# The shared expert's down product after the next batch's transposes, in the first FFN's preparation

**Profiler page.** The page is one execution under the profiler, slowest core; times in us unless marked ns, Lnnn a source line. Parts: engine busy times, 40 slices in busy tenths (PEclk is TensorE's granted clock), DMA queues, the critical chain, the costliest instruction groups (busy, mean ns, idle before and its releaser), DMA issues.

```text
span 1130.3 us, 20999 instructions
## 1 busy us (share of the span) xinstructions
PE 970.1 (86%) x6008; PEld 866.2 (77%) x6008; DVE 800.2 (71%) x2461; ACT 642.0 (57%) x1219; POOL 545.6 (48%) x552
## 2 busy tenths in 40 slices
PE   2676579989999899999999999999998988799940
PEld 2556468988998777787878788878777888799940
DVE  6777868774568577798888888886766765455853
ACT  3222135555776678685768686867545555477720
POOL 1077754442177527770606060606043677777772
PEclk9787789999999999999999999999999999899985
DMA  9311222334355311110101010101212233433765
GB/s 372 118 47 49 81 85 84 97 108 150 116 161 160 94 37 46 46 46 2 37 3 37 3 36 3 36 4 36 60 34 65 81 96 86 125 110 111 232 196 186
DMA packets 65150, 98.24 MB, mean 87 GB/s; under 512 B 14000, under 2 KB 48432, under 8 KB 64368
## 3 DMA queue, kind: packets, MB, share of 16 engines
q1 hardware_dynamic: 47760, 61.34, 17.7%
q0 software_dynamic: 17280, 35.56, 10.0%
HBM read 51.36 MB, written 49.48 MB: 89 GB/s over the span
## 4 chain that ended last, share of the span: by engine, by line
PE 67%; DVE 13%; issue 7%; ACT 6%; POOL 2%; DMA 2%; SPq 2%; POOLq 0%; DVEq 0%; ACTq 0%
PE rp L509 5%; PE rp L510 4%; PE rp L511 4%; PE accs L509 4%; PE rp L623 4%; PE accs L511 4%; PE accs L510 4%; PE rp L625 4%; PE rp L624 4%; PE rp L567 3%; PE rp L568 3%; PE rp L613 3%; PE accs L641 3%; PE accs L640 3%; PE m L719 3%
## 5 line engine op out<-in xcount | busy, mean ns | idle before, releaser
L1364 POOL DMA_INDIRECT xs<-xn,idx x256 | 259.4, 1013 | 386.8 <-DVE idx L1111 284.1
L1409 POOL DMA_INDIRECT yg<-ys,row x128 | 131.9, 1030 | 113.2 <-DMA ys<-yo 66.8
L1388 POOL DMA_INDIRECT ys<-v_lf,ids x156 | 151.0, 968 | 64.4 <-issue 43.9
L1215 DVE TENSOR_TENSOR es_l<-rp,es_h 128x256 fp32r<-128x256 f32 x156 | 65.8, 422 | 121.1 <-ACT u L817 117.6
L898 ACT ACTIVATE ua<-rp 128x1024 f32<-128x1024 f32 x64 | 65.5, 1024 | 121.0 <-PE rp L511 119.7
L623 PE MATMUL rp<-wb,es_h 128*128 x312 | 115.8, 371 | 8.2 <-issue 6.8
L808 ACT ACTIVATE es_h<-rp 128x256 fp32r<-128x256 f32 x156 | 59.6, 383 | 96.8 <-PE rp L625 95.2
L509 PE MATMUL accs<-a_h,v_h 128*128 128x512 f32 x256 | 106.1, 414 | 6.4 <-DVE gate L1324 4.5
L511 PE MATMUL accs<-a_l,v_h 128*128 128x512 f32 x256 | 103.4, 404 | 0.0
L510 PE MATMUL accs<-a_h,v_l 128*128 128x512 f32 x256 | 102.9, 402 | 0.0
L625 PE MATMUL rp<-wb,es_h 128*128 x312 | 102.0, 327 | 0.0
(11 more groups left out here) (211 smaller groups left out, 2801.6 us busy)
## 6 DMA issues: line engine op xcount, KB each, us to landing
xld<-xs SPq DMA_DIRECT2D x78, 130.0 KB
xld<-xs SPq DMA_DIRECT2D x78, 128.0 KB
ys<-yo SPq DMA_DIRECT2D x78, 128.0 KB
yz<-ys SPq DMA_DIRECT2D x32, 256.0 KB, 4.6
X<-x SPq DMA_DIRECT2D x8, 512.0 KB, 16.5
xs<-xn,idx POOLq DMA_INDIRECT x256
out<-X SPq DMA_DIRECT2D x16, 256.0 KB, 3.3
ys<-v_lf,ids POOLq DMA_INDIRECT x156, 2.4
```

The source lines that it names most:

```text
L1364: gp.indirect_dma_start(out=xs[g.k], out_offset=at, in_=xn_tile(i, t, g.width), in_offset=None)\
L1388: gp.indirect_dma_start(out=ys[TILES[f][m][0].k], out_offset=at, in_=tile(leaving(m), k), in_offset=None)\
L1409: gp.indirect_dma_start(out=yg[:, at % 4, q, j, :], out_offset=None, in_=ys[g.k], in_offset=place)\
```

**Starting point.**

| what | value |
|---|---|
| median of 3 runs | 1132.05 us (1131.79 to 1133.72) |
| profiled execution | 1132.05 us, span 1130.3 us, granted TensorE clock 0.943 |
| TensorE busy | 970.1 us (86% of the span) |
| VectorE busy | 800.2 us (71%) |
| ScalarE busy | 642.0 us (57%) |
| GpSimd busy | 545.6 us (48%) |
| chain that ended last | TensorE 67%, VectorE 13%, issue 7%, ScalarE 6% |

**Computes.**

```python
x = L0_attn_x                                   # (8, 1024, 128), float32
x = x + 0.5 * ffn(layernorm(x))                 # the first FFN: where the change acts
x = x + attn(layernorm(x))
x = x + 0.5 * ffn(layernorm(x))

def ffn(x):                                     # D 128, H 176, E 8 experts, top 2
    scores = softmax(x @ gate_w.T)
    _, idx = top_k(scores + gate_b, 2)
    rw = ...                                    # the scores of the two chosen experts, 0 elsewhere
    h = silu((x @ w1 + b1) * (x @ w3 + b3))     # of every expert
    y = einsum('te,ted->td', rw, h @ w2 + b2)
    z = silu((x @ sw1 + sb1) * (x @ sw3 + sb3)) @ sw2 + sb2   # the shared expert
    return y + z
```

**Patch.** In the slot table of the first FFN's preparation `down` moves from slot 15 to slot 17, `residual` from 16 to 18, and the names stand in another order. On TensorE the down product of a batch now comes after both transposes of the next batch and directly ahead of its own `prefix`; on VectorE `residual` comes after both `split` stages of the next batch and directly ahead of its own `place`. The instructions themselves stay as they are.

```diff
 PREP = [
     dict(stats0=0, stats1=1, rstd=2, root=3, norm0=6, norm1=7, turn0=7, split0=8, turn1=8, split1=9, logits=10, third_a=10,
          third=11, shift=11, first_a=11, silu=12, times_a=12, rest=12, third_b=13, act_a=13, softmax=13, times_b=13,
-         act_b=14, order=14, rank=15, down=15, select=16, residual=16, prefix=17, place=18,
+         act_b=14, order=14, rank=15, select=16, down=17, prefix=17, residual=18, place=18,
          weights=19),
```

**Predicted.** Until the experts start, a chain across the engines was taken as the bound, afterwards a nearly full TensorE. Period gains of 0.7 and 1 to 2 us summed to about 4 to 6, capped near 5 by GpSimd: 1127.0 us, range 1122.0 to 1131.5.

**After the run.** Change in run time: -0.81%.

The changed kernel takes 1123.36 us (median of 4 runs, 1120.59 to 1124.66) against 1132.82 us, the median of the kernel before with a fourth run added: 9.46 us faster, ratio 0.9919 with a 95% interval of 0.9897 to 0.994.

What follows compares the result with a forecast made beforehand.

Steps and rivals of the forecast that it cites:

- The down product held up the next batch: Preparations: the next batch's splits would lie under the down product; logits start near 119.4 instead of 119.96 us.
- TensorE's clock: TensorE from down product into logits, third and first: without the 2.46 us gap, products should outrun the 0.82 to 0.84 clock.
- GpSimd's cap: Scatters of batches 0 to 3 could end at most about 5 us earlier; experts start after them, limiting the gain.
- The terms that were too small: Four preparation periods: 0.7 us gained in the one traced, 1 to 2 in the others, about 4 to 6 in sum.
- may add some: Beside the first expert tiles: fewer slow-clock products might add to the gain; no size given.
- The other way: Down product waits for `norm1`, `place` for the residual; without clock recovery about 1 us lost per period, 1136 us; slower: 0.08.

Runs made afterwards that it cites:

- the first filling: Kernel before, order untouched, with 28 to 68 idle products ahead of each down product and 12 to 24 ahead of each logits, batches 0 to 5: 1131.75 us.

**Why the prediction was right, and where it was too small.**

The kernel was forecast at 1127 us, faster, with a gain of 4 to 6 us; it took 1123.36 us, 9.46 us less than before.

- **The main cause** is a shorter chain of preparations. Before, VectorE did the residual, which waits for the down product, ahead of the next batch's splits, and the logits started 4.5 to 5.3 us behind the down product. Now the splits lie under the down product, and TensorE goes on without that gap. From batch 0's `times_a` (VectorE's step that closes a period) to batch 4's it takes 86.69 us instead of 93.88, 7.19 us less, and the sixth batch's `times_a` comes at 147.02 instead of 157.83 us. The chain that ended last goes through these preparations in both kernels, and in the changed kernel the saving shows in TensorE's products, which run faster behind the closed gap (6.92 of the 7.19 us, see the third point). Over eight kernels the profiled span moved with the sixth batch's `times_a` to within 2.2 us (in the changed kernel 10.81 us earlier, and the span 8.6 us shorter), with the first expert tile only to within 4.0 us. With idle products on TensorE ahead of the logits and the old order, the first expert tile came only 1.06 us earlier and the kernel took 1127.82 us instead of 1132.25.
- **The down product held up the next batch.** The prediction's step, that the splits would lie under the down product and the logits follow it without a gap, was right: 0.09 us from one to the other instead of 4.54 us, and a middle period of 20.7 to 22.0 us where 20.8 was reckoned. VectorE's order, the residual behind the splits, is what it takes. With TensorE's order of batches 0 to 3 put back and VectorE's kept, the kernel took 1121.85 us, and of its 7.19 us in the four periods 5.20 are logits that follow the down product sooner. With VectorE's put back and TensorE's kept, it took 1151.55 us, because the splits then stood behind a residual that waited 6.32 us for a later down product. The prediction named TensorE's order first; for batches 0 to 3 that part is not needed.
- **TensorE's clock** was forecast to recover for the products behind the closed gap, and it did: the third and first products took 0.39 to 0.40 us a row, but for the first of each batch (0.48 us), in all four of these periods, where before most took 0.63 us. This is where the changed kernel's time comes from. In the four periods the down product starts 18.47 us later in sum and the logits wait 18.72 us less, which is nearly even; the down products are 3.44 us shorter and the stretch from the logits to `times_a` is 3.48 us shorter. The clock did not rise everywhere. The window of 60 to 90 us shows 0.67 of full speed, before it was 0.84, and the down product of the middle periods still took 5.0 to 5.5 us against 3.74 us at 2.4 GHz. And not all of the speed counts: logits to the next `times_a` was 6.39 us in three periods, set by VectorE without a wait. That the clock can be worth as much as the reordering shows in the old order with idle products sized to TensorE's gaps: 1123.22 us. The Trainium skill ("TensorE: Matmul & The Clock Gate", "Part 1: The HAM clock gate") says that the array is throttled unless activity releases it; the trace agrees, with a granted clock of 1.00 from 60 to 120 us with the gaps overfilled against 0.82 to 0.84 without.
- **GpSimd's cap** was named at about 5 us, with the gain reaching the end through the scatters and the start of the experts. This step did not hold as stated. The scatters ended 5.81 us earlier and the first expert tile came 6.05 us earlier, but the profiled span shrank by 8.6 us, and the chain that ended last has no scatter in it up to 150 us. The cap is also not at 5 us: with idle products sized to the gaps the first batch was scattered from 49.91 instead of 53.42 us, and the stream ended 7.85 us earlier (133.43 instead of 141.28 us). It lies close, though. With TensorE's order of batches 0 to 3 put back, the kernel reached batch 4's `times_a` 1.26 us sooner than the changed one, but started its experts within 0.01 us of it (140.03 and 140.04 us), after 1.66 us of waiting for the load. A run with 2 us of idle work on GpSimd behind the scatters of batches 0, 1 and 2 took 1129.01 us, but it held up VectorE as well and so does not tell the two apart.
- **The terms that were too small.** The four periods were forecast to give 4 to 6 us and gave 7.19: the first became 4.76 us shorter, not 1 to 2, as its down product ran at full clock (3.79 instead of 6.57 us), the second 0.48 us longer, the third 2.15 and the fourth 0.76 us shorter (0.7 was reckoned). The rest was left at "may add some": the period behind them, beside the first expert tiles, became another 3.62 us shorter, and its stretch from the sixth batch's logits to `times_a` took 6.79 instead of 9.81 us. The window of 150 to 180 us shows the clock at 1.00 instead of 0.85. How this part divides between the clock and the new order of the later batches was not separated.
- **The other way**, 1136 us if TensorE's clock does not recover and each period loses about a microsecond, did not come: the products behind the logits ran faster, and batch 0's indices were written at 51.06 instead of 52.84 us and batch 3's at 114.61 instead of 120.42 us.

**What to carry to other kernels.**

When one engine's queue holds a result that comes late ahead of work that is ready, move the consumer too, not the producer alone: in the first four batches the consumer's place on VectorE was worth the whole gain, and the producer's place without it cost 19 us (1151.55 against 1132.25). A stream that the chain feeds (here 16 scatters of 1.26 us a batch) is a bound only where the chain that ended last goes through it; here it did so with TensorE's order put back and with idle products, and in neither of the two kernels compared. A probe that gives one engine idle work has to be looked at on the others too: the memset on GpSimd held up VectorE. A short chain with gaps on TensorE has a second price, the low clock; filling the gaps with idle products shows that price, if they are no longer than the gap.

**What the runs showed of the hardware that was not expected.**

A float32 product of 128 by 128 by 128 counts as two instructions and takes 0.223 us at the full clock (20 of them in 4.46 us), twice what had been reckoned when the first filling was sized. One gap of 6.25 us on TensorE in place of two of 3.67 and 2.46 us, beside shorter ones in both, gave hardly more clock: the three windows from 30 to 120 us have a mean of 0.81 (0.87, 0.67, 0.89), before 0.79 (0.72, 0.84, 0.82). What changed most is the place of the low stretch: in the period from batch 3 into batch 4 it covers the first products of the down stage (0.63 us a row) and is over before the third and first products (0.39 us a row, where before half of them took 0.63 us).

While a memset of 1.96 us ran on GpSimd, a VectorE instruction on 128 by 8 numbers took 2.66 us instead of 0.17 us and ended with it.
